# Two-layer expert kernel: routing tables spread over four tiles, row one-hots on GpSimd, and another order in the expert rounds

### What does this kernel compute?

```python
x = x + xattn(layernorm(x), ids, ctx, ctx, ctx)   # y = (silu(h Wg) * (h Wu)) Wd, one expert per token
h = rmsnorm(layernorm(x)) * norm_w
scores = softmax(h @ gate_w.T); top 4 of 32, weights normalised to sum 1
pos = place of (token, expert) among the expert's tokens; dropped from place 512 on
routed[token] += weight * ((silu(g) * u) @ w2[e])      # g, u = split(h @ w13[e]), inner width 256
out = x + layernorm(x) + routed + (silu(h @ sg) * (h @ su)) @ sd
```

### Which lines change?

- **Tables.** The small operations of iteration 4 are spread over iterations 3, 4, 5 and 6. `TABLED` is 9, not 7: PE turns the columns and DVE writes `tab2` in iteration 9. `early` stays at 10 and 11.
- **Row one-hots on POOL.** DVE's compare of 128 x 512 goes. POOL makes four compares of 128 x 128 for each g, in its iteration i for `hots_of(i + 1)`, before it waits for y(i). PE's `table(g)` waits for them (`hot_rows`).
- **Third tile.** Tiles 2 and 3 of the rounds lie in `spare_tiles`, no longer in y's buffers, so the gathers of block 1 come without the wait for y's DMAs; the waits stand behind them.
- **First rows.** In every round ACT and DVE do the rows of the next block before the second half of the hidden values.
- **Third tile in the rounds.** PE does `down(3)` before `turned_rows(4)`.
- **Last round.** In the last round `down(0)` and `down(1)`, their scaling and their indices come before `gate_up(1)`, not after it.

```diff
-        TABLED = 7
+        TABLED = 9
-        e_xg = [xg[:, 0], xg[:, 1], xg[:, 2], xg[:, 3], late[:, 0:D]]
+        e_xg = [xg[:, 0], xg[:, 1], late[:, 4 * D:5 * D], late[:, 5 * D:6 * D], late[:, 0:D]]
@@ pool, for i in range(G) @@
                 if i == LATE:
-                    pool.wait_ge(sums[0], 16 * ((G - 3 + 1) // 2))
-                    gather(2, 0)
-                    pool.wait_ge(sums[1], 16 * ((G - 3) // 2))
-                    gather(3, 0)
-                    pool.wait_ge(s["g1"], LATE)
-                    gather(4, 0)
+                    for j in TILES[1]:
+                        gather(j, 0)
+                    for q in range(2):
+                        pool.wait_ge(sums[q], 16 * ((G - 3 + 1 - q) // 2))
+                for g in hots_of(i + 1):
+                    pool.wait_ge(s["selected"], 1)
+                    wait(pool, s["table"], (g - 1) * K)
+                    for k in range(K):
+                        row = nc.gpsimd.tensor_scalar(hot[:, g % 2 * K + k, 0:P], m.iota_row[:], sel[:, 2, g, k:k + 1], None, ALU.is_equal)
+                    row.then_inc(s["hot_rows"], 1)
                 pool.wait_ge(s["y"], i + 1)
@@ tensor, table(g) @@
+                pe.wait_ge(s["hot_rows"], g + 1)
@@ tensor, step @@
                 if not first:
                     down(2, turn - 1)
+                    down(3, turn - 1)
                 turned_rows(4, turn)
                 if not first:
-                    down(3, turn - 1)
                     down(4, turn - 1)
+                if last:
+                    down(0, turn)
+                    down(1, turn)
                 gate_up(1, turn)
                 if not last:
                     turned_rows(0, turn + 1)
                     turned_rows(1, turn + 1)
-                down(0, turn)
-                down(1, turn)
+                    down(0, turn)
+                    down(1, turn)
@@ scalar, step @@
                 high_a(0, 0, turn)
-                high_a(0, 1, turn)
                 high_rows(2, turn)
                 high_rows(3, turn)
+                high_a(0, 1, turn)
@@ vector, one_hot(g) @@
-                dve.tensor_tensor(hot[:, base:base + K, 0:P], ..., ALU.is_equal)
@@ vector, for i in range(2, TILED + 1) @@
-                if i == TABLED - 3:
+                if i == 3:
...
+                if i == 4:
...
+                if i == 5:
...
+                if i == 6:
...
@@ vector, step (block 1 in the same way) @@
                 gated(0, 1, turn)
-                low_half(0, 1, turn)
                 low_rows(2, turn)
                 low_rows(3, turn)
+                low_half(0, 1, turn)
+                if last:
+                    add_rows(0, turn)
                 low_rows(4, turn)
```

More of the change, by code:

```diff
@@ L807, in shared_routing_and_experts @@
             "marked", "counted", "ranked", "g1", "sil", "a", "t2", "t2hi", "t2lo", "g2", "y", "sum0", "sum1", "sum2", "sum3", "sum4", "chain", "lent0", "lent1", "lent2", "lent3", "lent4", "lent5", "pchain",
-            "tile_col", "tile_row", "hot", "table", "slots", "last_row", "pads", "raw0_a", "raw0_b", "raw0_c", "raw1_a", "raw1_b", "raw1_c"))
+            "tile_col", "tile_row", "hot", "table", "slots", "last_row", "selected", "hot_rows", "raw0_a", "raw0_b", "raw0_c", "raw1_a", "raw1_b", "raw1_c"))
         gx, raw, sums = [m.s[f"rows{i}"] for i in range(RING)], [{"rows_" + x: s[f"raw{i}_{x}"] for x in "abc"} for i in range(2)], [s[f"sum{i}"] for i in range(5)]
@@ L1321, in step @@
                     scaled(4, columns[2], turn - 1)
+                if last:
+                    columns = columns_of(act, m.tab2, 0, turn)
+                    scaled(0, columns[0], turn)
+                    scaled(1, columns[1], turn)
                 if not last:
@@ L1329, in step @@
                 high_a(1, 0, turn)
-                high_a(1, 1, turn)
                 if not last:
@@ L1333, in step @@
                     high_rows(1, turn + 1)
-                columns = columns_of(act, m.tab2, 0, turn)
-                scaled(0, columns[0], turn)
-                scaled(1, columns[1], turn)
+                high_a(1, 1, turn)
+                if not last:
+                    columns = columns_of(act, m.tab2, 0, turn)
+                    scaled(0, columns[0], turn)
+                    scaled(1, columns[1], turn)
             step(0, first=True)
@@ L1472, in _ @@
             k_(dve.tensor_copy(sel[:, 2], seli[:, 2]))
+            dve.sem_inc(s["selected"], 1)
+            two_tiles, whole, large, length, upto, ahead, begin, seg, nth, inside = (blk[:, r] for r in (0, 0, 1, 2, 3, 4, 5, 5, 6, 7))
+            value = blk[:, 8:11]
+            n_half, n_whole, n_turns, is_small, slot, place_of = (blkcol[:, r:r + 1] for r in range(6))
+            found = blkcol[:, 5:8]
+            many = blk[:, 7]
+            n_large = ahead[:, E2 - 1:E2]
             for i in range(2, TILED + 1):
@@ L1480, in _ @@
                     low_weights(0, early(i), 0)
-                if i == TABLED - 3:
-                    two_tiles, whole, large, length, upto, ahead, begin, seg, nth, inside = (blk[:, r] for r in (0, 0, 1, 2, 3, 4, 5, 5, 6, 7))
-                    value = blk[:, 8:11]
-                    n_half, n_whole, n_turns, is_small, slot, place_of = (blkcol[:, r:r + 1] for r in range(6))
-                    found = blkcol[:, 5:8]
-                    many = blk[:, 7]
+                if i == 3:
                     dve.tensor_scalar(is_small, m.part_id[:], float(MAX_TURNS), None, ALU.is_lt)
@@ L1598, in step @@
                     low_weights(0, "rows_b", turn + 1)
-                add_rows(0, turn)
+                    add_rows(0, turn)
                 low_weights(1, "rows_c", turn)
+                if last:
+                    add_rows(1, turn)
                 gated(1, 0, turn)
@@ L1603, in step @@
                 gated(1, 1, turn)
-                low_half(1, 1, turn)
                 if not last:
@@ L1607, in step @@
                     low_rows(1, turn + 1)
+                low_half(1, 1, turn)
             step(0, first=True)
```

5 lines of the change are left out of this document (1 added, 4 removed).

### Where does the old version spend its time?

The page is one execution under the profiler, slowest core; times in us unless marked ns, Lnnn a source line. Parts: engine busy times, 40 slices in busy tenths (PEclk is TensorE's granted clock), DMA queues, the critical chain, the costliest instruction groups (busy, mean ns, idle before and its releaser), DMA issues.

```text
span 661.4 us, 13810 instructions
## 1 busy us (share of the span) xinstructions
PE 598.8 (91%) x3665; PEld 516.4 (78%) x3667; DVE 442.4 (67%) x1033; ACT 361.0 (55%) x603; POOL 360.4 (54%) x369
## 2 busy tenths in 40 slices
PE   2899999999998999799999999999999999999990
PEld 1777788888786877689879888888987978888870
DVE  6778888876997795575666657566565665756620
ACT  5547666665321224456566566665756666666540
POOL 5736777556320113536656566575665755666432
PEclk9999999999997999799999999999999999999995
DMA  7511233447642585868898988989898898888453
GB/s 290 185 40 59 94 111 135 169 163 240 210 51 31 116 222 100 263 177 225 220 270 207 243 231 229 261 196 275 204 231 258 213 254 214 236 251 198 104 61 51
DMA packets 43469, 120.50 MB, mean 182 GB/s; under 512 B 5808, under 2 KB 6960, under 8 KB 42928
## 3 DMA queue, kind: packets, MB, share of 16 engines
q0 software_dynamic: 22720, 55.06, 39.0%
q1 hardware_dynamic: 20720, 65.09, 29.0%
HBM read 88.42 MB, written 36.96 MB: 190 GB/s over the span
## 4 chain that ended last, share of the span: by engine, by line
PE 27%; issue 16%; DVE 13%; ACT 9%; DVEq 5%; DMA 4%; POOL 1%; ACTq 1%; POOLq 0%; SPq 0%
ACT wh L1239 5%; DVE wl L1395 4%; PE sps_t L210 3%; PE sps_gu L210 3%; PE sps_t L212 3%; PE sps_gu L212 3%; PE sps_gu L211 3%; PE sps_t L211 3%; DVEq L177 3%; ACT s_xth L1245 2%; DVE s_xtl L1401 2%; DVE both L1574 2%; PE sps_table L1142 1%; PE sps_cols L1136 1%; PE sps_y L210 1%
## 5 line engine op out<-in xcount | busy, mean ns | idle before, releaser
L1395 DVE TENSOR_TENSOR wl<-raw,wh 128x1024 fp32r<-128x1024 f32 x96 | 116.4, 1223 | 65.5 <-ACT wh L1239 50.9
L1239 ACT ACTIVATE wh<-raw 128x1024 fp32r<-128x1024 f32 x96 | 100.9, 1051 | 1.1 <-DMA raw<-in_experts_w 1.1
L1008 POOL DMA_INDIRECT both<-hb_dram,gather x64 | 78.3, 1223 | 32.3 <-issue 18.6
L1020 POOL DMA_INDIRECT out<-r_oh,scatter x32 | 51.1, 1598 | 69.5 <-ACT r_oh L1303 57.7
L210 PE MATMUL sps_gu<-s_xth,wh 128*128 128x256 f32 (+1 forms) x256 | 78.3, 306 | 2.2 <-DVE s_xtl L1401 1.1
L211 PE MATMUL sps_gu<-s_xtl,wh 128*128 128x256 f32 (+1 forms) x256 | 76.6, 299 | 0.0
L212 PE MATMUL sps_gu<-s_xth,wl 128*128 128x256 f32 (+1 forms) x256 | 76.6, 299 | 0.0
L210 PEld LDWEIGHTS sps_gu<-s_xth,wh 128*128 128x128 f32 x256 | 49.3, 193 | 9.4 <-issue 8.0
L1020 POOL DMA_INDIRECT out<-r_rank,scatter x16 | 25.9, 1616 | 51.2 <-DMA out<-spare_tiles,scatter 29.3
L211 PEld LDWEIGHTS sps_gu<-s_xtl,wh 128*128 128x128 f32 x256 | 49.3, 193 | 0.6
L212 PEld LDWEIGHTS sps_gu<-s_xth,wl 128*128 128x128 f32 x256 | 49.3, 193 | 0.0
(11 more groups left out here) (389 smaller groups left out, 1804.2 us busy)
## 6 DMA issues: line engine op xcount, KB each, us to landing
raw<-in_experts_w SPq DMA_DIRECT2D x96, 512.0 KB
craw<-in_ctx_w SPq DMA_DIRECT2D x4, 1024.0 KB, 7.9
out<-hb_dram SPq DMA_DIRECT2D x4, 1024.0 KB, 13.3
out<-both POOLq DMA_DIRECT2D x13, 256.0 KB, 4.1
both<-hb_dram SPq DMA_DIRECT2D x10, 256.0 KB, 5.3
spare_tiles<-hb_dram SPq DMA_DIRECT2D x6, 256.0 KB, 6.1
both<-hb_dram,gather POOLq DMA_INDIRECT x64
sraw<-in_sg SPq DMA_DIRECT2D x1, 512.0 KB
```

The costliest lines, as they stand in the source:

```text
L1008: pool.indirect_dma_start(e_xg[j][0:n], None, hn_rows, bass.IndirectOffsetOnAxis(ap=gidx[0:n, j:j + 1], axis=0)).then_inc(e_gx[j], 16)
L1020: pool.indirect_dma_start(m.out, bass.IndirectOffsetOnAxis(ap=sidx[0:n, j:j + 1], axis=0), e_y[j][0:n], None, compute_op=ALU.add).then_inc ...
L1239: nc.scalar.activation(m.wh[:, b, ROWS[part]], m.raw[:, b, ROWS[part]], ACT.Copy).then_inc(e_hi[b][part], 1)
L1395: dve.tensor_tensor(m.wl[:, b, ROWS[part]], m.raw[:, b, ROWS[part]], m.wh[:, b, ROWS[part]].bitcast(F32), ALU.subtract).then_inc(e_lo[b][p ...
```

### What were the times without the change?

| | |
|---|---|
| median of three runs | 659.98 us |
| the profiled execution | 663.33 us, span 661.4 us |
| PE busy | 598.8 us (91%) |
| DVE, ACT, POOL busy | 442.4 (67%), 361.0 (55%), 360.4 us (54%) |
| mean DMA rate | 182 GB/s |
| granted TensorE clock | full, but for three stretches at half |

### What was predicted before the run?

PE, busy for 91% of the span, was taken as the bound, so only its waits and clock could give much. Five terms, -16.6 - 5.7 + 8.4 - 4.3 - 4.0 = -22.2 us, gave a median of 637.8; own range 630 to 642.

### Did it help?

Faster: a run takes 3.2% less time than it did.

The changed kernel takes 639.39 us (median of 4 runs, 636.24 to 642.54), against 660.44 in the same comparison: a ratio of 0.968, 95% interval 0.962 to 0.973. The forecast was 637.8 in 630 to 642, so direction and size were right. The terms behind it were not all right: term 1 was priced 5 us too low and lost 6 us again to a mechanism held for a rival, and term 5 came out 3.3 us short. That these errors nearly cancel is luck.

What follows compares the result with a forecast made beforehand.

Steps and rivals of the forecast that it cites:

- term 1: Inner expert rounds: PE's 1.2 us wait at `turned_rows(4)` goes 14 times, covered by `down(3)`; -16.6 us.
- term 5: Last round: its own wait goes and the last adds come earlier, with `down(0)`, `down(1)` ahead of `gate_up(1)`; -4.0 us.
- rival 2: Rounds: the two blocks' adds wait for each other's landings, so half the inner rounds' gain is lost; +8.3 us, 14%.
- Term 2: Pass 2, table arithmetic: spreading it over four tiles removes the stall before a copy of y; -5.7 us.
- Term 3: Pass 2, first weights: `counted` comes later, so ACT waits about 10 us and PE about 6.4; a loss, +8.4 us.
- Term 4: Start of the rounds: gathers no longer wait for y's DMAs, and the half clock goes with even chance; -4.3 us.
- rival 1: Pass 2: DVE holds POOL, so compares take 0.87 us each and POOL runs short of time; +8.3 us, 12%.
- rival 3: Pass 2: POOL's compares set the pace, at 1.2 us each +29 us, slower than before from 1.09; 8%.
- Rival 4: Pass 2: the table stall stays, since the spread pieces still make PE wait; -0.7 instead of -5.7 us, 8%.

Runs made afterwards that it cites:

- experiment 3: The changed kernel with each of the 80 scattered adds of the expert rounds cut to 16 rows: 633.06 us, ratio 0.959.
- experiment 4: The changed kernel with the last round in its old order, `down(0)` and `down(1)` behind `gate_up(1)`: 641.82 us, ratio 0.973.
- experiment 7: The changed kernel with every scattered add cut to 16 rows and the last round in its old order: 629.17 us, ratio 0.953.
- experiment 12: The kernel before with PE's order alone changed, `down(3)` ahead of `turned_rows(4)`, ACT's and DVE's orders as before: 645.00 us, ratio 0.977.
- experiment 6: The changed kernel with the small table operations put back in one piece in DVE's iteration 4, `TABLED` staying 9: 645.14 us, ratio 0.977.
- experiment 10: The changed kernel with the row one-hots by DVE again, one 128 x 512 compare a table, none on POOL: 639.67 us, ratio 0.970.
- experiment 11: The changed kernel with tiles 2 and 3 gathered into y's buffers again, behind the wait for y's DMAs: 643.53 us, ratio 0.975.
- experiment 5: The changed kernel with each of POOL's 64 compares made twice, the second waiting for the first: 678.93 us, ratio 1.027.
- experiment 1: The changed kernel with `TABLED` 8, not 9, and the first two weight pieces one tile later (iterations 11 and 12): 633.69 us, ratio 0.960.

### Why was the prediction right, and where not?

**Term 1, mis-sized twice.** "The six of `down(3)` take 1.40" and PE's stop "goes in whole": right. But the stop was taken as 1.2 us from the waits view, and that view counts from the modelled end of the product before, 0.40 after its start, though products follow each other every 0.234. The product ahead of the wait, before:

```profile
412.40 0.40 PE L212 MATMUL sps_t<-wh,s_xtl 128*128 128x512 f32 x1
```

From its start at 412.40 to `turned_rows(4)` at 414.05 are 1.65 us, so the stop costs 1.65 - 0.23 = 1.42. 23.53 - 21.98 = 1.55 us a round, 21.7 in 14 rounds, is what experiment 3 and the profiled execution of experiment 4 show; where the last 0.13 a round lies I haven't traced. Of that the changed kernel's profiled execution lost 6.2 again, to the ring of adds: rival 2 came in part. The ring shows in its chain of waits (start, length, what was in flight):

```profile
390.80 6.90 DMA out<-normw,scatter
...
401.06 8.38 DMA out<-spare_tiles,scatter
...
414.17 7.34 DMA out<-normw,scatter
```

From 390.80 to 414.17, the same add one round later, are 23.4 us, over the 21.98 that PE needs. The landings in it take 6.9 to 8.4 us, not the 5.34 of the last round from which the prediction computed 17.9. The ring passes through DVE, which the prediction's ring of POOL's issues and landings leaves out: `add_rows` waits for the landing of the same tile's last add before it writes the new indices, and it stands in DVE's order among the operations that PE needs. In the changed kernel's rounds (290 to 600 us) DVE's index copies waited 10.7 us for landings, 19 times. In the three profiles whose 14 rounds take 307.72 us (experiments 3, 4 and 7) they never did; in all the others with the new order they did. PE's only repeated wait in the rounds is short:

```profile
PE sps_t L210 <- ACT r_rank L1311: 4.2, 9, 0.7
```

**Rival 2** had the price too high (8.3 us; against 307.72 it was 6.2 in the changed kernel's profiled execution, 2.2 to 4.1 in eight others with whole adds, 5.0 in experiment 12 with its own wait in it, none in that of experiment 4) and the mechanism right. Its price had a slip of its own: a ring of 23.3 us can't give rounds of 22.9, and would have left only 0.2 a round of the gain.

**Term 2, right to 1 us, for another split and from a misread row.** The forecast gave the whole gain to the splitting. Experiment 6: 4.1 for the splitting, the rest is room on DVE, in line with the 2.1 of experiment 10. The 8.84 us that the prediction took for DVE's busy time in two tiles is the weight loads of PE in that row; DVE's number is the third, 7.12. By it the spread pieces would have needed 8 to 9 of 10.8 us, with room to spare. In the changed kernel DVE was busy for 10.2 of 10.6 us (194.53 to 205.12), since the pieces are longer than 1 to 2 us each and the column one-hots take longer beside POOL's compares (below). That "it just fits" came true is luck.

**Term 3, right in each step** (above). The net +7.3 instead of +8.4 has the same unpriced room on DVE in it: experiment 10 needs 1.9 more in that piece. That this is the cause of the difference is argued, not shown.

**Term 4, right:** -3.8 for -4.3. The half clock at the start of the rounds was halved, 3.4 us for 6.8, which is what "an even chance" was worth; experiment 11 brings both back.

**Term 5, wrong.** The step that failed: "With `down(0)`, `down(1)` ahead of `gate_up(1)` the first add can start at ... 636.9 ... The products in front of it all stay the same in number." Their number is the same, but they had filled PE's time while ACT and DVE made the hidden values of block 1. PE after, then POOL's last adds:

```profile
608.94 0.47 PE L210 MATMUL sps_t<-wh,s_ath 128*128 128x512 f32 x1 [1.00 <-ACT normw L1311]
...
621.83 0.50 PE L210 MATMUL sps_t<-wh,s_xth 128*128 128x512 f32 x1 [2.87 <-DVE s_xtl L1594]
...
627.43 0.39 PE L212 MATMUL sps_t<-wh,s_xtl 128*64 128x512 f32 x1
...
613.38 1.43 POOL L1020 DMA_INDIRECT out<-normw,scatter  x1 [0.30 <-issue]
619.07 1.56 POOL L1020 DMA_INDIRECT out<-r_oh,scatter  x1 [4.25 <-DVE scatter L1429]
...
630.81 1.44 POOL L1020 DMA_INDIRECT out<-normw,scatter  x1 [0.30 <-issue]
```

PE stands 1.0 us before `down(0)`, whose bank ACT has not yet freed, and 2.87 before `down(2)` for the low half that nothing covers now, and the clock falls once more (to half for 3.4 us between 622 and 626): the last product starts 21.6 us after `turned_rows(4)`, not 15.9 as in experiment 7. About 0.7 of the 2.87 is no lost cover but the edit's own work: DVE now writes block 1's three indices ahead of the hidden values, and the first operation on those starts 0.63 us after the weights' low part ends, where in the old order (experiments 4 and 7) it follows at once:

```profile
616.98 1.23 DVE L1408 TENSOR_TENSOR wl<-raw,wh 128x1024 fp32r<-128x1024 f32 x1 [7.22 <-ACT wh L1247]
618.12 0.62 DVE L1429 COPY scatter<-scatter 128x1 int32 x3
618.84 0.49 DVE L1590 TENSOR_TENSOR spare_tiles<-spare_tiles,sps_table 128x320 f32<-128x320 f32 x1
```

And the first add of the last round couldn't come earlier, since the adds of round 14 are late: the last of them is issued 7.5 us after `turned_rows(4)` (613.38), 5.6 before (631.45 less 625.87). With real adds the two orders end alike, 24.0 to 25.0 us in the profiles of either; with short adds, where the landings hold nothing, the new one loses 3. What remains of the forecast 4.0 is the last round's own wait, 1.4, less 0.7 for the order; on average over the profiles with whole adds the order costs 0.4.

**Rivals 1 and 3.** POOL's compares, one table and two tables:

```profile
183.28 1.77 POOL L1036 TENSOR_SCALAR r_hot<-iota_row,r_sel 128x128 fp32r<-128x128 f32 x3 [1.50 <-DVEq L1484]
186.27 2.00 POOL L1036 TENSOR_SCALAR r_hot<-iota_row,r_sel 128x128 fp32r<-128x128 f32 x3
...
258.57 1.07 POOL L1008 DMA_INDIRECT spare_tiles<-hb_dram,gather  x1 [0.30 <-issue]
```

Four in a row took 2.35 us, 0.59 each (forecast 0.56 by shape), the next eight 5.98, 0.75 each, with single ones up to 1.8. DVE's column one-hots ran beside both. That is what rival 1 spoke of, but it stopped short of its point: 0.72 on average over the tables, and no product of PE waited for `hot_rows`; one weight load did, for 0.3 us. The margin was small, 0.74 by the prediction's sum. That sum then held at twice the price (experiment 5). The rule of the Trainium skill on the shared ports ("SBUF — State Buffer", "SBUF: two separate sides") is in agreement in so far as both engines slow each other: DVE's four column one-hots took 2.24 us beside the first four compares (from 183.94), and 1.80 in experiment 10, where POOL has no compares, as before. But a wait of each compare for a whole one-hot, 1.0 us by the prediction, didn't come. No run takes DVE's work away from POOL's, and none separates the ports from other causes, so the ports as the cause are argued, not shown.

**Rival 4** (table stall stays) is out: the copies of y(4) and y(5) are 5.71 apart.

So the total was right because errors cancelled: term 1 gained 1.0 us less than forecast, term 4 0.5 less and term 5 3.3 less, and on the other side terms 2 and 3 came out 2.1 better and the time ahead of y(0) 1.2: 22.2 - 4.8 + 3.3 = 20.7, all by the profiled executions. The time ahead of y(0) is nothing that the change does, and how much term 1 loses to the adds differs from execution to execution.

### What carries over to other kernels?

Before moving work out of a gap to make something behind it earlier, ask what the work covered there: the products moved ahead in the last round were the cover of a hidden value's way through two engines. Price a stop of PE from start to start of its instructions, not from the idle time shown. And when a wait that paced a loop is gone, compute the next ring with latencies from inside the loop, not from its quiet end.

### What did the runs show of the hardware?

A landing of a scattered add took 5.3 us at the quiet end and, in the chain of waits, 6 to 8 in the rounds, where the DMA share was 0.9, and what the ring of adds costs differs by up to 6 us between executions. A compare of 128 x 128 on POOL took 0.60 us with no one-hot of DVE beside it, little more than one to bf16 of that shape (0.558). After PE's wait of 6.9 us in pass 2 the clock was at half for 6.8 us, and after a stop of 1.65 us in experiment 6 for 3.4; with the wait gone (experiment 1) it stayed full up to the last round, at the start of the rounds too. The length of the stop doesn't settle the length of the stretch: the same stop of 2.87 us in the last round came with 3.4 us at half clock in the changed kernel and with 6.8 in experiment 1.
